# The order of VectorE's first steps: the low part of the first G ahead of the statistics of batches 1 to 3

### What does this kernel compute?

```python
# x: (4, 256, 32, 32) float32; 1024 positions per batch, C = 256
h = group_norm(x, gn_w, gn_b)                     # 32 groups, per batch
q, k, v = conv1x1(h, wq, bq), conv1x1(h, wk, bk), conv1x1(h, wv, bv)
w = softmax(einsum('bcq,bck->bqk', q, k) / sqrt(C))
x = x + conv1x1(einsum('bqk,bck->bcq', w, v), wo, bo)
# second block, on that x
att = einsum('bcn,bdn->bcd', fa, fa)              # fa = x as (b, c, n)
att_c = softmax(max(att) - att)
out_ch = beta * einsum('bcd,bdn->bcn', att_c, fa) + x
fb, fc, fd = conv1x1(x, wb, bb), conv1x1(x, wc, bc), conv1x1(x, wd, bd)
att_s = softmax(einsum('bkn,bkm->bnm', fb, fc))
out_pos = alpha * einsum('bcm,bnm->bcn', fd, att_s) + x
return out_ch + out_pos
```

### What does the change do?

In VectorE's list, `lG.0.0` (and `aB`) come directly behind `gb`. The statistics of batch 1 come ahead of the first row maximum, those of batch 2 behind it, and those of batch 3 behind the second row maximum. Nothing else is changed: the instructions are the same, and the other engines' lists too.

```diff
 DVE_ORDER = """
-    bn.0.0 bn.0.1 hb spread.0 gvar.0 hs st1.0 x0n.0.0 x0n.1.0 gs x0n.1.1 x0l.0.0 lA x0l.0.1 bn.1 gb bn.2 lG.0.0 aB
-    bn.3 max0.0.0 hw cb max0.0.1 r0.0.0 lS max0.0.2 lB max0.0.3 b0.0.0 r0.0.1 lG.0.1 r0.0.2 spread.1 lV.0.1 b0.0.1
+    bn.0.0 bn.0.1 hb spread.0 gvar.0 hs st1.0 x0n.0.0 x0n.1.0 gs x0n.1.1 x0l.0.0 lA x0l.0.1 gb lG.0.0 aB
+    bn.1 max0.0.0 bn.2 hw cb max0.0.1 bn.3 r0.0.0 lS max0.0.2 lB max0.0.3 b0.0.0 r0.0.1 lG.0.1 r0.0.2 spread.1 lV.0.1 b0.0.1
     gvar.1 lV.0.0 b0.0.2 r0.0.3 max0.0.4 b0.0.3 st1.1 max0.0.5 r0.0.4 lW xn.1.0 r0.0.5 bnd.0 xn.1.1 max0.0.6 b0.0.4
```

### What did one profiled run look like?

The page is one execution under the profiler, slowest core; times in us unless marked ns, Lnnn a source line. Parts: engine busy times, 40 slices in busy tenths (PEclk is TensorE's granted clock), DMA queues, the critical chain, the costliest instruction groups (busy, mean ns, idle before and its releaser), DMA issues.

```text
span 399.7 us, 5677 instructions
## 1 busy us (share of the span) xinstructions
PE 384.5 (96%) x2033; PEld 202.2 (51%) x2033; DVE 296.4 (74%) x506; ACT 263.7 (66%) x397; POOL 48.3 (12%) x45
## 2 busy tenths in 40 slices
PE   3889999999999999999999999999999999999996
PEld 3645644446554544445456444454454554555444
DVE  4989997865698887568898867366769796988611
ACT  3526777695788866578787568628667769866700
POOL 1400114022000710020000220402000300000013
PEclk9989999999999999999999999999999999999999
DMA  7710456359026275650664525486343699275745
GB/s 243 273 44 0 104 108 142 68 119 182 18 52 148 64 156 108 157 107 10 149 156 94 120 54 126 121 176 134 77 105 89 95 228 169 56 141 122 160 129 184
DMA packets 154978, 47.88 MB, mean 120 GB/s; under 512 B 151716, under 2 KB 152680, under 8 KB 154952
## 3 DMA queue, kind: packets, MB, share of 16 engines
q1 hardware_dynamic: 153552, 43.47, 49.9%
q0 software_dynamic: 1248, 4.06, 3.0%
q10 hardware_dynamic: 152, 0.00, 0.0%
HBM read 5.58 MB, written 4.19 MB: 24 GB/s over the span
## 4 chain that ended last, share of the span: by engine, by line
PE 88%; DVE 6%; ACT 2%; issue 1%; DMA 1%; POOL 1%; SPq 0%; DVEq 0%; ACTq 0%; POOLq 0%
PE sum_ps L1030 14%; PE sum_ps L1031 14%; PE sum_ps L1032 14%; PE score_ps L1030 12%; PE score_ps L1032 12%; PE score_ps L1031 12%; PE score_ps L1162 3%; PE score_ps L1190 3%; DVE bn_raw L859 2%; PE score_ps L1176 1%; DVE pieces L625 1%; DMA x<-in_x_dram 1%; POOL xn_l L403 1%; ACT exps L463 1%; DVE negmax L829 1%
## 5 line engine op out<-in xcount | busy, mean ns | idle before, releaser
L625 DVE SCALAR_TENSOR_TENSOR pieces<-exps,recip,pieces 128x1024 f16<-128x1024 f32 x64 | 89.9, 1415 | 6.2 <-ACT pieces L475 5.9
L829 DVE TENSOR_REDUCE negmax<-score_ps 128x1 f32<-128x1024 f32 x64 | 77.8, 1215 | 16.8 <-PE score_ps L1032 8.5
L475 ACT ACTIVATE pieces<-exps,recip 128x1024 f16<-128x1024 f32 x64 | 72.2, 1138 | 19.8 <-DVE recip L837 16.2
L463 ACT ACTIVATE exps<-score_ps,negmax_s,block 128x1024 f32<-128x1024 f32 x32 | 38.4, 1199 | 24.4 <-DVE negmax_s L830 23.0
L1030 PE MATMUL score_ps<-xn_h,g_h 128*128 128x512 f16 x128 | 49.3, 385 | 1.6 <-DVE g_l L622 1.6
L463 ACT ACTIVATE exps<-score_ps,negmax_s,scales 128x1024 f32<-128x1024 f32 x32 | 38.4, 1199 | 17.2 <-DVE negmax_s L830 12.6
L1032 PE MATMUL score_ps<-xn_h,g_l 128*128 128x512 f16 x128 | 49.3, 385 | 0.0
L1031 PE MATMUL score_ps<-xn_l,g_h 128*128 128x512 f16 x128 | 49.1, 383 | 0.0
L1030 PE MATMUL sum_ps<-land,v_h 128*128 128x512 f16 x128 | 48.5, 379 | 0.0
L1032 PE MATMUL sum_ps<-land,v_l 128*128 128x512 f16 x128 | 48.5, 379 | 0.0
L1031 PE MATMUL sum_ps<-land,v_h 128*128 128x512 f16 x128 | 48.5, 379 | 0.0
(11 more groups left out here) (239 smaller groups left out, 679.8 us busy)
## 6 DMA issues: line engine op xcount, KB each, us to landing
x<-in_x_dram SPq DMA_DIRECT2D x8, 512.0 KB, 4.3
out_dram<-x POOLq DMA_DIRECT2D x15, 256.0 KB, 2.9
land<-pieces SPq DMA_TRANSPOSE x64, 3.8
x<-in_L_conv_wk_dram SPq DMA_DIRECT2D x1, 256.0 KB, 5.5
x<-in_L_conv_wq_dram SPq DMA_DIRECT2D x1, 256.0 KB, 5.8
x<-in_L_conv_wo_dram SPq DMA_DIRECT2D x1, 256.0 KB, 6.1
x<-in_L_conv_wv_dram SPq DMA_DIRECT2D x1, 256.0 KB, 6.3
land<-in_L_conv_wd_dram SPq DMA_DIRECT2D x1, 256.0 KB, 6.0
```

The costliest lines, as they stand in the source:

```text
L463: act.activation(exps[:, n % DEPTH, :], score_ps[s][:, :], ACT.Exp, bias=negmax_s[:, at], scale=unit_of(use), accum_out=rowsum[:, at]).the ...
L475: act.activation(pieces[:, n % DEPTH, 0, :], exps[:, n % DEPTH, :], ACT.Copy, scale=recip[:, n % RING:n % RING + 1]).then_inc(high_piece, 1)
L625: return dve.scalar_tensor_tensor(dst, src, scale, high_part, ALU.mult, ALU.subtract)
L829: link(dve.tensor_reduce(negmax[:, at], ps[:, :], AX.X, ALU.max, negate=True))
```

### How long did it take before?

| what | value |
|---|---|
| time, median of 3 runs | 401.62 us (400.02 to 402.06) |
| span of the profiled execution | 399.7 us |
| TensorE (PE) busy | 384.5 us, 96% |
| VectorE (DVE) busy | 296.4 us, 74% |
| ScalarE (ACT) busy | 263.7 us, 66% |
| GpSimd (POOL) busy | 48.3 us, 12% |
| chain that ended last, by engine | PE 88%, DVE 6%, ACT 2% |
| largest VectorE line of that chain | bn_raw L859, 2% |

### Did it help?

Change in run time: +0.96%.

The kernel became slower: 405.17 us median (404.99 to 406.73) against 401.62 us, ratio 1.0096 with a 95% interval of 1.0068 to 1.0125.

What follows compares the result with a forecast made beforehand. VectorE and TensorE were taken as full from 43 to 57 us, TensorE as dense behind. VectorE's 3.6 us lateness, less about 0.6 given back, makes TensorE wait about 3: 401.6 + 3.0 = 404.6 us, range 402.4 to 407.0.

Steps and rivals of the forecast that it cites:

- The low part would be able to start as soon as the high part is made: First G on VectorE: low part starts at 22.63 instead of 23.32 us, first scores about 0.7 us earlier.
- 4.92 - 0.69 - 0.65 = 3.6 us late: VectorE reaching the scales: two returned passes 4.92 us, less early start 0.69, less idle ahead of second row maximum 0.65.
- Small waits of VectorE up to 47 us: VectorE behind the scales: small waits up to 47 us should give back about 0.6 us of its 3.6 us lateness.
- three new waits: TensorE ahead of the weight bounds, the first V and the later batches' averages: about 3 us together, staying to the end.
- What is lost by 57 us would stay to the end: Behind 57 us TensorE is dense, busy 17.58 of 18 us; its new waits, about 3 us, stay to the end.
- Another stretch at half the clock: TensorE's new waits may also bring another half-clock stretch, adding one or two us.
- The way to be no slower: Later row maxima have slack the rows hide, only the earlier scores count: 400.9 us; chance of within 0.5% 0.22.

### Why was the prediction right, and which step missed?

The main cause of the slowdown: the low part of the first G can't start before ScalarE has made its high part, so moving two passes of statistics behind it left VectorE idle for 4.03 us, and the passes came back among the first row maxima, where VectorE is what TensorE waits for. With the statistics of batches 2 and 3 made short (0.6 us in place of 2.46 each), in the same order, the kernel took 401.3 us, the time of before; with the statistics put back into the idle stretches and the low part of G left early it took 401.8 us. The kernel after takes 405.17 us, 3.55 more than before.

- The low part would be able to start as soon as the high part is made, and the first scores 0.7 us earlier. Right in kind, too large in size: the scores start at 24.34 instead of 24.76 us, 0.42 us earlier, in an execution that was 0.2 us behind already at 18.5 us. Nothing of it arrives, though: at the first row maximum 0.24 us were left (28.83 against 29.07), since more of the first tile ran in the half-clock stretch (it took 4.46 us in place of 4.26), and the kernel that keeps the early low part and has the statistics back is no faster than before (ratio 1.0009, 0.9988 to 1.0030).
- VectorE would reach the scales 4.92 - 0.69 - 0.65 = 3.6 us late: two passes, less the early start, less an idle stretch ahead of the second row maximum. Measured 3.78 us (37.08 against 33.30). The idle 0.65 us was used up, but each pass costs 2.38 us in the row instead of 2.46, and the early start gave 0.24 instead of 0.69. The two sizes missed in opposite directions, so the sum is closer than its terms.
- Small waits of VectorE up to 47 us would give back about 0.6 us. This is the term that missed: they gave nothing. At the fifth row maximum VectorE is still 3.77 us late (53.65 against 49.88). The waits that were to absorb it, 0.29 us ahead of the averages' sums and 0.27 ahead of a low part of V, are still there, now 0.44 and 0.27: they end on TensorE and ScalarE, which by then wait for VectorE themselves. TensorE's averages at 46.98 us wait for an exponential of ScalarE, and that one for VectorE's low part of the weights (44.23 us), so the waits move with VectorE.
- TensorE would have three new waits, of about 3 us together, ahead of the weight bounds, the first V and the averages. All three are there, and longer by the missing give-back: 1.74 + 1.64 + 0.45 = 3.8 us, or 3.4 less the 0.42 us by which the scores start earlier. At the averages TensorE is 3.76 us late (46.98 against 43.22).
- What is lost by 57 us would stay to the end. Right: behind the fifth row maximum every one of six kernels took 349.8 to 349.9 us.
- Another stretch at half the clock might come on top. It didn't. The rows by stretch of the kernel before and then of the kernel after (stretch, length, busy time of PE, PEld, DVE, ACT and POOL, granted TensorE clock, DMA share, GB/s) have about the same clock, 0.76 and 0.78, in 25 to 32 us, and in both traces it is 1.00 in all that follows to 57 us:

```profile
25.00:32.00 7.00, 7.00 (x28) 3.13 (x27) 4.90 (x12) 1.40 (x3) 0.00 (x0) 0.76 0.01 2
```

```profile
25.00:32.00 7.00, 6.38 (x23) 2.39 (x21) 5.40 (x9) 1.50 (x3) 0.00 (x0) 0.78 0.00 1
```

- The way to be no slower, slack at the later maxima that the rows hide, doesn't exist: from 32 to 43 us VectorE is busy for 10.69 of 11 us, and already for 10.64 before the change.

So the time forecast, 404.6 us, was 0.6 below the measured 405.17. The step that missed is the give-back of 0.6 us that never came. The scales' lateness was forecast 0.2 us short as well; the spans of the two profiled executions differ by 3.8 us and the medians by 3.55, so that the two numbers meet as closely as they do is partly chance.

### What carries over to other kernels?

Long work without a deadline (here the statistics, wanted only at 43 us) is cheapest where an in-order engine must wait anyway. Before moving an urgent step ahead of it, ask when the step's input is there: the gain ends at that moment (0.42 us here), while the filler leaves a hole (4.03 us here) and has to be placed again, perhaps where the engine is the bound. And small waits in a stretch where two engines wait for each other in turn were no reserve for a delay here; they travelled with it.

### What did the runs show of the hardware?

Where TensorE's half-clock stretch falls differs between executions, and behind a long wait it came on top of the wait. Before and after the change it lies in the first tile of scores, behind an idle 1.62 or 1.03 us. With the statistics of batches 2 and 3 both ahead of the first row maximum, the work up to there and the idle 1.03 us were the same as after the change, and yet the first two tiles ran at full clock (granted clock 1.00 from 25 to 32 us, starts of matmuls of 512 columns 0.22 us apart, the level of 2.4 GHz); the stretch came behind a wait of 4.13 us (0.43 us apart, the level of 1.2 GHz) and cost TensorE an estimated 2.7 us. With the statistics put back into the idle stretches the profiled execution had a stretch in the first G as well, behind an idle 2.68 us, and its scales started 0.9 us later than before the change.

The Trainium skill, TensorE: Matmul & The Clock Gate, Part 1: The HAM clock gate, says that the gate which follows how busy the engine has been recently has just these two levels, and that the number of matmuls at the lower one varies from run to run. These traces agree, with 0.43 and 0.22 us as the only two steady distances.

The stretch also hides part of the difference between two kernels. Beside the experiments the kernel before ran 23 times; the four executions with a granted clock of 1.00 over the whole span took 399.60 to 400.04 us, the others 401.08 to 402.80. With the two passes made short it was the same (four at 1.00, 399.63 to 399.90 us, the others 401.14 to 403.57). With the statistics put back and the low part of G early, the one execution at 1.00 took 401.53 us, no less than the others (401.20 to 403.08), and with the passes of batch 2 alone moved ahead of the first row maximum 403.38 (403.58 to 404.93). So the kernel with the statistics put back equals the kernel before in the median, and perhaps not where both run without a half-clock stretch. That rests on one execution, of which there is no trace, so its cause stays open.
